# Eight slots in place of four for the early expert blocks, and the normalised rows copied within SBUF

## What was changed

The early blocks get eight slots: the four of before and the four slots of pt, the attention weights, which are free when the last attention product is done. A list says which slot each block takes. x1 is no longer stored to DRAM and read back: two transfers copy it from SBUF into rows. In the last sequence those copies stand behind the refills of blocks 10 and 13 in SyncE's queue, where the stores and loads stood between those of blocks 6 and 12.

```diff
-EARLY_SLOTS = 4
+EARLY_SLOTS = 8
+OLD_SLOTS = 4
+SLOT_OF = [0, 1, 2, 3, 0, 1, 2, 4, 5, 6, 7, 3, 0, 4, 5, 6, 7]
+USE_OF = [SLOT_OF[:n].count(slot) for n, slot in enumerate(SLOT_OF)]
...
+    pt_room = [pt[:, n, :, :].rearrange("p h t -> p (h t)")[:, 0:WROW + BT * ROW] for n in range(PT_SLOTS)]
-    up_e = [*[room[:, 0:w1] for room in early_room], rope[:, 0:w1]]
+    up_e = [*[room[:, 0:w1] for room in early_room], rope[:, 0:w1], *[room[:, 0:w1] for room in pt_room]]
...
-        def store_x1(b, half):
-            wait_apart(sp, CONSTS_IN, (x1_ready, 2 * b + half + 1))
-            sp.dma_start(x1_dram[bass.ds(b * T + half * BANK, BANK), :].rearrange("(i p) c -> p i c", p=P),
-                         x1[:, HT * half:HT * (half + 1), :]).then_inc(x1_out[half], 16)
-
         def load_rows(b, half):
 
-            waits = [(x1_out[half], 16 * b + 16)]
+            waits = [(x1_ready, 2 * b + half + 1)]
...
-                sp.dma_start(rows[:, half, r, :, 0:C],
-                             x1_dram[bass.ds(b * T + half * BANK, BANK), :].rearrange("(i p) c -> p i c", p=P))\
-                  .then_inc(rows_in[half], 16)
+                sp.dma_start(rows[:, half, r, :, 0:C], x1[:, HT * half:HT * (half + 1), :]).then_inc(rows_in[half], 16)
...
-                    store_x1(b - 1, 0)
                     load_rows(b - 1, 0)
-                    store_x1(b - 1, 1)
...
-            n = i % EARLY_SLOTS
+            n = SLOT_OF[i]
...
-            if i >= EARLY_SLOTS:
-
-                sp.wait_ge(early_y_ready, i - EARLY_SLOTS + 1)
+            if USE_OF[i]:
+
+                sp.wait_ge(early_y_ready, max(j for j in range(i) if SLOT_OF[j] == n) + 1)
+            elif n >= OLD_SLOTS:
+                sp.wait_ge(pv_done, QUADS * B * NG)
...
-        for i in range(EARLY_SLOTS):
+        for i in range(11):
             load_early(i)
-        for i in range(EARLY_SLOTS, EARLY_SLOTS + IN_UNIT):
+        load_rows(B - 1, 0)
+        for i in range(11, 14):
             load_early(i)
-        store_x1(B - 1, 0)
-        load_early(7)
-        load_rows(B - 1, 0)
-        for i in range(8, 11):
-            load_early(i)
-        store_x1(B - 1, 1)
-        load_early(11)
         load_rows(B - 1, 1)
-        for i in range(12, EARLY):
+        for i in range(14, EARLY):
             load_early(i)
...
-            sp.wait_ge(early_y_ready, max(i for i in range(EARLY) if i % EARLY_SLOTS == n + 1) + 1)
+            sp.wait_ge(early_y_ready, max(i for i in range(EARLY) if SLOT_OF[i] == n + 1) + 1)
...
-                    dve.wait_ge(x1_out[half], 16 * b)
+                    dve.wait_ge(rows_in[half], 16 * CHOICES * b)
```

More of the change, by code:

```diff
@@ L54 @@
 EARLY = -(-(CHOICES * (N - T) - E * (BLK - 1)) // BLK)
-EARLY_SLOTS = 4
+EARLY_SLOTS = 8
+OLD_SLOTS = 4
+SLOT_OF = [0, 1, 2, 3, 0, 1, 2, 4, 5, 6, 7, 3, 0, 4, 5, 6, 7]
+USE_OF = [SLOT_OF[:n].count(slot) for n, slot in enumerate(SLOT_OF)]
+assert len(SLOT_OF) == EARLY
 NBLK_LATE = NBLK - EARLY
@@ L204, in wait_apart, with attention @@
         eng.wait_ge(sem, value)
-def attention(nc, ctx, x, xT, ropeT, wqkvT, bqk, bv_rows, wpT, bp_rows, wr, br_rows, x1_dram, rows_dram, y_dram, w_all, carry, table,
+def attention(nc, ctx, x, xT, ropeT, wqkvT, bqk, bv_rows, wpT, bp_rows, wr, br_rows, rows_dram, y_dram, w_all, carry, table,
               y_early, dest_early, early_written, rooms, room_w_in, room_rows_in, ident):
@@ L310, in attention @@
     v_room = v_st[:, :, :].rearrange("p i c -> p (i c)")
-    up_e = [*[room[:, 0:w1] for room in early_room], rope[:, 0:w1]]
-    down_e = [*[room[:, w1:WROW] for room in early_room], v_room[:, 0:WROW - w1]]
-    xin_e = [*[room[:, WROW:] for room in early_room], v_room[:, WROW - w1:WROW - w1 + BT * ROW]]
+    pt_room = [pt[:, n, :, :].rearrange("p h t -> p (h t)")[:, 0:WROW + BT * ROW] for n in range(PT_SLOTS)]
+    up_e = [*[room[:, 0:w1] for room in early_room], rope[:, 0:w1], *[room[:, 0:w1] for room in pt_room]]
+    down_e = [*[room[:, w1:WROW] for room in early_room], v_room[:, 0:WROW - w1], *[room[:, w1:WROW] for room in pt_room]]
+    xin_e = [*[room[:, WROW:] for room in early_room], v_room[:, WROW - w1:WROW - w1 + BT * ROW],
+             *[room[:, WROW:] for room in pt_room]]
     xin_e = [room.rearrange("p (j c) -> p j c", c=ROW) for room in xin_e]
@@ L371, in attention @@
     x1_ready = sem("x1_ready")
-    x1_out = [sem(f"x1_out{half}") for half in range(2)]
     route_const = sem("route_const")
@@ L832, in take_hidden_early @@
                 act.activation(hid_e[:, i % 2, k, :], hp_e(i, k), ACT.Relu,
-                               bias=down_e[i % EARLY_SLOTS][:, at:at + 1]).then_inc(early_hid_done, 1)
+                               bias=down_e[SLOT_OF[i]][:, at:at + 1]).then_inc(early_hid_done, 1)
         def pad_rows(experts_here):
@@ L1131, in take_hidden_early @@
                 at = HC * C + k
-                dve.tensor_scalar(hid_e[:, i % 2, k, :], hp_e(i, k), down_e[i % EARLY_SLOTS][:, at:at + 1], 0.0,
+                dve.tensor_scalar(hid_e[:, i % 2, k, :], hp_e(i, k), down_e[SLOT_OF[i]][:, at:at + 1], 0.0,
                                   ALU.add, ALU.max).then_inc(early_hid_done, 1)
         def finish_early(i):
-            n = i % EARLY_SLOTS
-            dve.wait_ge(early_rows_in[n], 16 * (i // EARLY_SLOTS + 1))
+            n = SLOT_OF[i]
+            dve.wait_ge(early_rows_in[n], 16 * (USE_OF[i] + 1))
             dve.tensor_copy(dest_early[:, i, :], xin_e[n][:, :, C + 1])
@@ L1401, in turn_early @@
         def turn_early(i):
-            n = i % EARLY_SLOTS
-            pe.wait_ge(early_rows_in[n], 16 * (i // EARLY_SLOTS + 1))
+            n = SLOT_OF[i]
+            pe.wait_ge(early_rows_in[n], 16 * (USE_OF[i] + 1))
             if i == 0:
@@ L1418, in up_early @@
         def up_early(i):
-            n = i % EARLY_SLOTS
-            pe.wait_ge(early_w_in[n], 32 * (i // EARLY_SLOTS + 1))
+            n = SLOT_OF[i]
+            pe.wait_ge(early_w_in[n], 32 * (USE_OF[i] + 1))
             pe.wait_ge(early_xt_done, i + 1)
@@ L1437, in down_early @@
                     ins = pe.matmul(yp_e[:, C * j:C * (j + 1)], hid_e[:, i % 2, k, P * j:P * (j + 1)],
-                                    down_e[i % EARLY_SLOTS][:, C * k:C * (k + 1)], start=k == 0, stop=k == HC - 1)
+                                    down_e[SLOT_OF[i]][:, C * k:C * (k + 1)], start=k == 0, stop=k == HC - 1)
             ins.then_inc(early_yp_full, 1)
@@ L1819, in program @@
 def program(nc, x, xT, ropeT, wqkvT, bqk, bv_rows, wpT, bp_rows, wr, br_rows, w_all, out):
-    x1_dram = nc.dram_tensor("x1_dram", (N, C), F32, kind="Internal").ap()
     rows_dram = nc.dram_tensor("rows_dram", (REGION * E + BLK, ROW), F32, kind="Internal").ap()
@@ L1834, in program @@
         with ExitStack() as ctx:
-            attention(nc, ctx, x, xT, ropeT, wqkvT, bqk, bv_rows, wpT, bp_rows, wr, br_rows, x1_dram, rows_dram,
+            attention(nc, ctx, x, xT, ropeT, wqkvT, bqk, bv_rows, wpT, bp_rows, wr, br_rows, rows_dram,
                       y_dram, w_all, carry, table, y_early, dest_early, early_written, rooms, room_w_in, room_rows_in, ident)
```

## What the kernel has to compute

```python
x = layernorm(x + attention(x))          # 16 heads of 8 channels, causal
logits = x @ Wr + br                     # 8 experts, the two largest are taken
gate = softmax(where(mask, logits, -inf))
h = relu(einsum('td,edh->teh', x, W1) + b1)      # d 128, h 512
y = einsum('teh,ehd->ted', h, W2) + b2
x = layernorm(x + einsum('ted,te->td', y, gate))
```

## Baseline

| what | before |
|---|---|
| time, median of 3 | 760.12 us (758.28 to 761.73) |
| the profiled execution | 756.04 us, its span 754.3 us |
| TensorE matmuls busy | 676.0 us (90%) |
| VectorE / ScalarE / GpSimd busy | 555.3 / 440.5 / 295.2 us |
| queue 1 (SyncE's and ScalarE's transfers) | 60.37 MB |

### Profiler output for the unedited kernel

How to read it: one execution, slowest core, us unless ns; L and a number is a source line. 1 busy time by engine, 2 the same in 40 slices (tenths; PEclk the granted TensorE clock), 3 DMA queues, 4 the chain that set the end, 5 groups by cost and what they waited for, 6 DMA issues and landing times. The chain is left out here.

```text
span 754.3 us, 16193 instructions
## 1 busy us (share of the span) xinstructions
PE 676.0 (90%) x5614; PEld 431.8 (57%) x5614; DVE 555.3 (74%) x1501; ACT 440.5 (58%) x927; POOL 295.2 (39%) x389
## 2 busy tenths in 40 slices
PE   4899999999999999999999999999898888999910
PEld 2555555555554555555455555454468777999910
DVE  5788888888998788899888899978244564444436
ACT  3007677766767666676766766757645433555506
POOL 7001224213125651312575122158315572775555
PEclk9558999999999799999999999999999999999965
DMA  3415204204520431452144055001616686977144
GB/s 102 80 27 77 89 3 58 44 16 68 102 89 18 75 64 21 74 108 76 24 75 72 18 83 134 1 18 42 181 63 189 182 248 210 353 249 222 45 157 178
DMA packets 56351, 74.20 MB, mean 98 GB/s; under 512 B 8381, under 2 KB 38847, under 8 KB 56272
## 3 DMA queue, kind: packets, MB, share of 16 engines
q1 hardware_dynamic: 47456, 60.37, 32.6%
q0 software_dynamic: 4544, 8.47, 3.4%
q10 hardware_dynamic: 4272, 4.35, 1.8%
HBM read 41.78 MB, written 14.76 MB: 75 GB/s over the span
## 5 line engine op out<-in xcount | busy, mean ns | idle before, releaser
L753 ACT ACTIVATE pt<-ring_exp 128x512 f32<-128x512 f32 (+2 forms) x640 | 319.0, 558 | 205.4 <-PE ring_exp L1310 200.6
L870 DVE TENSOR_REDUCE neg<-ring_max 128x1 f32<-128x512 f32 (+3 forms) x640 | 369.8, 629 | 50.3 <-PE ring_max L1294 38.4
L1289 PE MATMUL ring_max<-k_st,q_st 62*128 62x512 f32 (+3 forms) x768 | 269.3, 435 | 14.1 <-DMA k_st<-qk 7.9
L1310 PE MATMUL ring_exp<-q_st,k_st 64*128 64x512 f32 (+3 forms) x768 | 242.6, 411 | 2.7 <-DMA q_st<-shift_t 0.8
L1289 PEld LDWEIGHTS ring_max<-k_st,q_st 62*128 62x128 f32 x768 | 134.8, 197 | 98.7 <-DVE neg L870 81.7
L1326 PE MATMUL o_bank<-pt,v_aug 128*32 128x512 f32 (+3 forms) x1536 | 166.2, 505 | 9.6 <-issue 9.1
L1310 PEld LDWEIGHTS ring_exp<-q_st,k_st 64*128 64x128 f32 x768 | 127.3, 189 | 64.5 <-ACT pt L753 40.4
L634 POOL TENSOR_SCALAR_AFFINE_SELECT pt<-pt 128x512 f32<-128x512 f32 x128 | 81.5, 637 | 185.1 <-ACT pt L753 179.9
L1294 PE MATMUL ring_max<-mask_r,mask_l 64*128 64x64 bf16 x1024 | 112.1, 202 | 0.0
L649 POOL DMA_INDIRECT rows_dram<-rows,row_i x64 | 62.5, 976 | 16.4 <-issue 15.9
L1294 PEld LDWEIGHTS ring_max<-mask_r,mask_l 64*128 64x128 bf16 x1024 | 56.8, 101 | 20.2 <-issue 6.7
(11 more groups left out here) (209 smaller groups left out, 730.7 us busy)
## 6 DMA issues: line engine op xcount, KB each, us to landing
w<-in_w_all SPq DMA_DIRECT2D x16, 578.0 KB, 4.7
rows<-x_dram SPq DMA_DIRECT2D x16, 256.0 KB, 4.3
q_st<-high SPq DMA_DIRECT2D x60, 64.0 KB
k_st<-high SPq DMA_DIRECT2D x60, 64.0 KB
q_st<-qk SPq DMA_DIRECT2D x60, 64.0 KB
k_st<-qk SPq DMA_DIRECT2D x60, 64.0 KB
rooms<-in_w_all SPq DMA_DIRECT2D x6, 578.0 KB, 4.6
rooms<-in_w_all SPq DMA_DIRECT2D x8, 322.0 KB, 3.5
```

Source lines behind the costliest of these rows:

```text
L753: act.activation(pt[:, slot, head_slice(heads), 0:w], ring_exp[(FILL0[g] + k) % RING_EXP][:, 0:len(heads) * w] .rearrange("p (h w) -> p h ...
L870: dve.tensor_reduce(neg[:, q % 2, piece, head_slice(heads), i], ring_max[n % RING_MAX][:, 0:len(heads) * w].rearrange("p (h w) -> p h w", ...
L1289: last = pe.matmul(out, q_st[rows, q, h // 2, P * i:P * (i + 1)], k_st[rows, q, h // 2, k0:k0 + w], start=True, stop=not diag)
L1310: last = pe.matmul(ring_exp[s % RING_EXP][:, place * w:(place + 1) * w], k_st[rows, q, h // 2, P * j:P * (j + 1)], q_st[rows, q, h // 2, q ...
```

## Expected

The prediction took TensorE to bound the kernel nearly everywhere, and to lead among the early expert blocks. It summed 760.1 - 6.6 (refill waits) + 0.5 (given back at the hand-over) = 754.0 us, range 750.5 to 757.5 us.

## Measured

The edit saved 0.63% of the run time.

| what | before | after |
|---|---|---|
| time, median of 15 runs each | 757.92 us (752.41 to 761.73) | 752.64 us (747.47 to 754.63) |
| ratio after / before, with its 95% interval | | 0.9937 (0.9915 to 0.9959), or -4.8 us (-3.1 to -6.4) |
| the profiled execution, and its span | 756.04 us, 754.3 us | 754.16 us, 752.4 us |
| HBM read, written | 41.78, 14.76 MB | 37.59, 12.67 MB |

The two medians lie 5.3 us apart, and 4.8 us is what the ratio gives; the text goes by the ratio. The two spans differ by 1.9 us only. The profiled executions fall in different places of their ranges: up to the last attention product the one of after ran 2.5 us longer, in code that hardly changed. So the stages are compared from one anchor, the start of the last product of attention (o_bank), to the start of the y_fin loads ahead of the last layer norm; behind them both spans have 28.0 us.

What follows compares the result with a forecast made beforehand.

Steps and rivals of the forecast that it cites:

- All 6.6 us of waiting go: Early expert blocks behind the last attention unit: TensorE's four idle times ending with refills, 5.0 us slot 3, 1.6 us slot 0, vanish.
- In the attention loop nothing is won by the copy: Attention loop: TensorE does not wait for the x1 round trip through DRAM, so replacing it with one copy gains nothing.
- The late rows are there near 629, so 0.5 us is given back: Hand-over to late blocks: scatters end near 622.5, 2 us landing, about 4.5 us load; 0.5 us given back.
- 629 less 628.7: Hand-over: late rows there near 629 us, while TensorE could start at 628.7 us.
- The slow first matmuls could vanish in part; I don't count on it: First late matmuls took 3.49 us where later ones take 1.89; less idle time ahead could remove part, not counted.
- The late blocks only move: Late expert blocks: they run without gaps and only move in time.
- The way to end slower: Hand-over: late rows idle TensorE 3 us or more, lower clock over some three late blocks; 769 us; chance of slower 0.04.

## Afterwards

### Why the prediction was right, and where a term was off

The main cause of the gain is the doubling of the slots. With the eight slots alone and the x1 round trip through DRAM kept, the kernel took 751.8 us, a ratio of 0.9924 (0.9896 to 0.9951) to the kernel before; with the whole change 752.6 us, 0.9937 (0.9915 to 0.9959), or 4.8 us less. The times by themselves don't single the slots out, since the copy within SBUF alone, with four slots, took 752.5 us, a ratio of 0.9926 (0.9902 to 0.9950). The traces do: from the last attention product to the last early product the kernel before needs 65.41 us, the whole change 57.96, the slots alone 57.95 and the copy alone 63.68. With the slots every wait of TensorE for a refill is gone; with the copy alone 4.6 of 6.6 us remain.

**"All 6.6 us of waiting go."** Right, and a little small: from the last attention product to the last early product TensorE needs 57.96 in place of 65.41 us, 7.45 us less. Each of the four waits cost 0.13 to 0.17 us more than the idle time booked for it; the transposes behind it were also spread wider.

**"In the attention loop nothing is won by the copy."** No gain shows there: the last attention product started at 565.0, 566.7 and 568.9 us in three traces with the copy and at 566.4 to 569.5 us in five with the round trip, a spread that is wider than the difference of the means (0.6 us). But the copy does gain in the early blocks while there are four slots, which the prediction did not count. Before, the x1 store stood in SyncE's queue ahead of the refill for block 11 and held it for 3.2 us behind the moment at which its slot was free. Moving that one store behind the refill, with everything else as before, removed the wait of 2.5 us there, and the time fell by 2.1 us (0.9972, 0.9949 to 0.9996). The slots and the queue's order thus cure partly the same waits, and their gains don't add: the whole change is no faster than the slots alone. That the copy alone gained 5.6 us (3.8 to 7.4) is explained in part only. From the last attention product to the loads ahead of the last layer norm it is 1.2 and 3.0 us shorter than in two traces of the kernel before. Its trace is of its second slowest run out of ten; its six fastest had a mean granted clock of 0.942 to 0.950, where the fifteen runs of the kernel before, taken beside it, had 0.931 to 0.941. What brings that stays open.

**"The late rows are there near 629, so 0.5 us is given back."** This is the step that was mis-sized. The hand-over, from the start of the last early product to the first transpose of the late blocks, took 5.99 in place of 3.46 us, so 2.5 us are given back and not 0.5. The chain was the right one: GpSimd's last row scatters moved by 0.9 us only (0.8 was expected) while TensorE was through 7.45 us earlier. Three sizes were off. The scatters were given 2 us to land, a term with no row behind it, and SyncE got past them 4.4 us behind the end of the last one (624.87 to 629.32 us). The load of the rows was given 4.5 us, and TensorE started 3.6 us behind its issue. And TensorE itself was ready 0.8 us earlier than thought, as the waits had cost more than was booked for them. Together: 0.3 + 2.4 - 0.9 + 0.8 - 0.1 = 2.5 us, with 0.3 us from the prediction's own 629 less 628.7 and 0.1 us from the scatters.

With GpSimd's four y scatters of early blocks 8 and 9 moved behind the hand-over, and the rest of the change as it is, the hand-over took 3.66 us, and the kernel 748.4 us, a ratio of 0.9875 (0.9846 to 0.9905): GpSimd's chain did hold it. The same pair of traces shows what made the landing long. In the whole change the late weights (1.1 MB) are issued at 624.11 us, between the ends of the last two scatters, and the last scatter's 32 packets move from 627.5 to 628.8 us, 3.6 us behind the start of its issue, among the packets of the weights. In the reordered kernel the last scatter is issued 4.1 us ahead of the weights; its packets start 1.7 us behind the start of its issue, and it has landed at 618.68 us, 1.6 us behind its end. So 2 us would have done for a scatter that has the DMA engines nearly to itself. The Trainium skill, "DMA: Bandwidth & Descriptors", section "Queues, rings and completion order", says that each DMA engine goes round between the queues it has work for, a packet at a time. The trace agrees as far as both queues move side by side from 627.5 us on. Why none of the scatter's packets moved between 625.1 us, when the weights began, and 627.5 is not shown, and a kernel that issues the late rows ahead of the late weights was not run.

**"The slow first matmuls could vanish in part; I don't count on it."** It went the other way: with 3.97 us of idle time at the hand-over TensorE's granted clock was at half for the whole first late block, which took 4.77 in place of 4.26 us. With 1.64 us of idle time in the reordered kernel it stayed at full, and that block took 2.81 us. So a fall costs up to 2.0 us there.

**"The late blocks only move."** Right: 86.67 and 86.70 us. The way to end slower had two parts. The idle time of 3 us or more at the hand-over came about (3.97 us); the low clock over three late blocks did not, and was over with the first.

The sum was 6.6 - 0.5 = 6.1 us, the profile shows 7.45 - 2.53 - 0.51 + 0.03 = 4.4 us, and the timed runs 4.8 us. Two errors, 0.8 us too little gain and 2.5 us too little given back, partly cancel. That the measured 752.6 us lies as near to the predicted 754.0 as it does is in part luck: the sum started from a median of 760.1 us from three runs, where fifteen gave 757.9, and the gain itself was forecast 1.3 us too large.

### What to carry to other kernels

When waits for refills are spread over a stage, look for each whether the slot was not free or the queue was not: here more slots removed all of them, and one store moved behind a refill removed the longest at no cost in memory. Before a stage is shortened, list the chains that end at its far side and how long each needs to its landing, with what else is in the DMA queues by then: a row scatter landed 1.6 us behind its issue ahead of the late weights and over 4 us behind it beside them. Here a gain of 7.5 us in one stage shows as 4.4 us over the stretch, and taking work that is due later off GpSimd's chain brought 3.5 us more.

### What the runs showed of the hardware

A DMA that is small and quick by itself can be slow beside a large one: GpSimd's last row scatter (32 packets) began to move 1.7 us behind the start of its issue when SyncE's queue was empty, and 3.6 us behind it when 1.1 MB of weights had just been issued there. With the eight slots alone it was 3.8 us, again beside the weights. ScalarE's padding writes, for which the late rows wait too, held SyncE for 4.0 us in the kernel with the copy alone, where they were issued together with the weights, and for 0.6 us in the reordered kernel, where they were issued ahead of them.

An idle time of TensorE can cost more than itself. Behind idle times of 2.70 and 2.71 us in one trace and of 2.41 us in another the granted clock fell from 2.4 to 1.2 GHz for 3 to 4 us and the block behind took 1.7 us more; behind 2.54 and 2.45 us in a third trace it did not fall. At the hand-over to the late blocks it fell behind 1.44 (in two traces), 1.77 and 1.99 us of idle time and stayed up behind 1.51 and 1.64 us. So the length of one idle time did not decide it. The Trainium skill, "TensorE: Matmul & The Clock Gate", section "Part 1: The HAM clock gate (the "warmup" mystery)", says that the activity window runs freely, and that the number of slow matmuls at a kernel's start varies from run to run. The traces here show such variation in the middle of a kernel.

The row copies within SBUF (256 KB each) took a median of 5.3 us from issue to landing after the change; the loads of the same rows from DRAM took 4.3 us before it:

```profile
rows<-x_dram SPq DMA_DIRECT2D x16, 256.0 KB, 4.3
...
rows<-x SPq DMA_DIRECT2D x16, 256.0 KB, 5.3
```

So the copy is not the faster transfer. As far as its gain is explained, it is the store and its wait that left the queue.
